# Joining the two program blocks of a Mamba-and-experts kernel, and fetching the experts' weights during the last scans

### What is the reference?

```python
# x1 = x + LN(ssm(LN(x)))
xg = rmsnorm(xn) @ in_proj_w; x_inner, gate = split(xg)
xc = causal_conv(x_inner * silu(gate), conv_w)         # 4 taps, 512 channels
dt = softplus(xc @ dt_w + dt_b); A = -exp(A_log); Bm = xc @ B_w; Cm = xc @ C_w
h[t] = exp(dt[t] * A) * h[t-1] + dt[t] * Bm[t] * xc[t] # 16 states of 512 channels
y[t] = sum_s h[t] * Cm[t] + D_skip * xc[t]; out = y @ out_proj_w
# x2 = x1 + LN(moe(LN(x1)))
top_v, top_i = top_k(x @ gate_w, 2); top_p = softmax(top_v)
expert_out = sum over chosen e of top_p * ((silu(x @ Wg[e]) * (x @ Wu[e])) @ Wd[e])
shared = (silu(x @ Sg) * (x @ Su)) @ Sd
```

### Which lines change?

Both blocks become one, so each engine goes from its scan part to its tile part by itself. For this the buffers of both parts share three arenas of SBUF and the same 8 PSUM banks. SyncE issues the weights of experts 0 to 4 in slots 6, 14, 22, 30 and 38 of the last scan loop and those of experts 5 to 7 after the last scan; the zero rows of the last 64 rows of each `Wd` come by a DMA. The zero rows behind each expert are written by SyncE with plain DMAs at row numbers from registers. For chunk 7 the ranks stand ahead of the shared expert's matmuls, and VectorE makes the table ahead of the shared expert's products; for chunk 6 the last step of the shared expert moves to slots 24 to 28 of the trailing loop. In every chunk the one-hot rows are made by two GpSimd operations where two of VectorE's were, two reductions become one, three Silu operations become one, and the residual is added in four pieces. The loads of `x1_scratch` for the end wait until 8 tiles are done.

Indentation that the change only shifts is left out of this diff, and so are renamed slot tables and renamed buffers.

```diff
+LATE = {("sd0", NCH - 2): SLOTS + 24, ("sd1", NCH - 2): SLOTS + 26, ("sd", NCH - 2): (SLOTS + 26, SLOTS + 28),
+        ("rank", NCH - 1): 52, ("sg0", NCH - 1): 53, ("sg1", NCH - 1): 55, ("sg2", NCH - 1): 57, ("e2", NCH - 1): 53, ("sg", NCH - 1): (55, 57, 59), ("sg_silu", NCH - 1): 60,
+        ("su0", NCH - 1): 60, ("su1", NCH - 1): 61, ("su2", NCH - 1): 63, ("sgs", NCH - 1): (SLOTS + 1, SLOTS + 1, SLOTS + 1),
+        ("sd0", NCH - 1): SLOTS + 3, ("sd1", NCH - 1): SLOTS + 5, ("sd", NCH - 1): (SLOTS + 5, SLOTS + 7)}
+def slot(table, name, c):
+    return LATE.get((name, c), table[name])
...
+    arena = sb("arena", [P, E * EW])
+    take = places(arena)
+    w_in = take(KD, 2 * DI)
...
+    hh = take(2, ND, CH)
...
+    def weights(e, x_):
+        n = NF - 1
+        o, m = x_ * EW, FI - n * P
+        if x_:
+            e.wait_ge(s_wt, 80 * x_)
+        e.dma_start(arena[:, o:o + KD * FI].rearrange("p (k n) -> p k n", k=KD), Wg[x_].rearrange("(k p) n -> p k n", p=P)).then_inc(s_wt, 16)
+        o += KD * FI
+        e.dma_start(arena[:, o:o + KD * FI].rearrange("p (k n) -> p k n", k=KD), Wu[x_].rearrange("(k p) n -> p k n", p=P)).then_inc(s_wt, 16)
+        o += KD * FI
+        e.dma_start(arena[:, o:o + n * DM].rearrange("p (k n) -> p k n", k=n), Wd[x_][0:n * P, :].rearrange("(k p) n -> p k n", p=P)).then_inc(s_wt, 16)
+        e.dma_start(arena[0:m, o + n * DM:o + NF * DM], Wd[x_][n * P:FI, :]).then_inc(s_wt, 16)
+        e.dma_start(arena[m:P, o + n * DM:o + NF * DM], zro[m:P, 0:DM]).then_inc(s_wt, 16)
+    def sp_weights(e, k):
+        if k == 6:
+            all_filled(e, list(PROJ), NCH - 1)
+            weights(e, 0)
+        if k == 14:
+            weights(e, 1)
+        if k == 22:
+            weights(e, 2)
+        if k == 30:
+            e.wait_ge(s_scan, (NCH - 1) * SLOTS)
+            weights(e, 3)
+        if k == 38:
+            all_filled(e, ["y0", "y1", "y2", "y3", "out0", "out1"], NCH - 2)
+            weights(e, 4)
+    def pad_rows(e):
+        e.wait_ge(s_pad, 1)
+        for x_ in range(E):
+            row = e.value_load(padi[0:1, x_:x_ + 1], min_val=0, max_val=SPARE - P)
+            e.dma_start(xs_d[bass.ds(row, P), :], zro[:]).then_inc(s_padd, 16)
...
@@ in pool_post
-                e.tensor_copy(ixf[:], ix[:, :, 0:TOPK]).then_inc(s_cr, 1)
+            e.tensor_copy(ixf[:], ix[:, :, 0:TOPK].rearrange("p j k -> p k j")).then_inc(s_ch, 1)
+            e.wait_ge(s_ch, 3 * c + 1)
+            each = [P, TOPK * J, E]
+            oh8 = oh[:].rearrange("p k j e -> p (k j) e")
+            e.tensor_tensor(oh8, iota_e[:].unsqueeze(1).broadcast_to(each), ixf[:].rearrange("p k j -> p (k j)").unsqueeze(2).broadcast_to(each),
+                            ALU.subtract).then_inc(s_ch, 1)
+            e.wait_ge(s_ch, 3 * c + 2)
+            e.tensor_scalar(oh8, oh8, 0.0, None, ALU.is_equal).then_inc(s_ch, 1)
@@ in dve_post
-            if k == 56:
-                e.wait_ge(s_cr, 4 * c + 3)
-                for kk in range(TOPK):
-                    i = e.tensor_tensor(oh[:, kk, :, :], iota_e[:].unsqueeze(1).broadcast_to([P, J, E]),
-                                        ixf[:, :, kk:kk + 1].broadcast_to([P, J, E]), ALU.is_equal)
-                i.then_inc(s_cr, 1)
...
@@ in the loops over the slots
+            if loop == NCH:
+                sp_post(e, 1, NCH - 1)
+                for x_ in (5, 6, 7):
+                    e.wait_ge(s_ht, NCH * SLOTS)
+                    weights(e, x_)
...
+                if loop == NCH - 1:
+                    sp_weights(e, k)
...
-            e.wait_ge(s_pad, 1)
-            for x_ in range(E):
-                e.indirect_dma_start(out=xs_d, out_offset=bass.IndirectOffsetOnAxis(ap=padi[:, x_:x_ + 1], axis=0),
-                                     in_=zro[:], in_offset=None).then_inc(s_padd, 16)
-            e.wait_ge(s_padd, 16 * E)
-            e.wait_ge(s_sc, 16 * J * TOPK * NCH)
...
-                    if loop == NCH + 1 and k == 4:
+                if loop == NCH and k == SLOTS - 1:
                         table_ends(e)
-                    if loop == NCH + 1 and k == 5:
                         table_tiles(e)
...
+    def sync_tiles(e):
+        pad_rows(e)
+        e.wait_ge(s_x1s, 16 * NCH)
+        e.wait_ge(s_shs, 16 * NCH)
+        e.wait_ge(s_sc, 16 * J * TOPK * NCH)
+        e.wait_ge(s_dn, E)
...
+    def pool_tiles(e):
+        e.wait_ge(s_tab, 1)
+        e.wait_ge(s_z, 16 * (E + 1))
+        e.wait_ge(s_padd, 16 * E)
+        e.wait_ge(s_sc, 16 * J * TOPK * NCH)
             for t in range(-2, NT + 1):
+            if t == 1:
+                e.wait_ge(s_shs, 16 * NCH)
...
+    def pe_tiles(e):
+        for b in range(NQ):
+            e.wait_ge(free[b], max(n for i, n in PLACE.values() if i == b))
+        e.wait_ge(s_tab, 1)
             pe_turn_in(e, 0)
```

More of the change, by code:

```diff
@@ L61, in bank_table @@
         for k in range(SLOTS):
[L62 to L63 removed]
+            for names, c, now in ((POST, loop - 2, SLOTS + k), (PROJ, loop + 1, k), (POST, loop - 1, k), (LEAD, loop + 2, k)):
+                turn += [(name, c) for name in names if 0 <= c < NCH and slot(names, name, c) == now]
     return {use: (i % NQ, i // NQ + 1) for i, use in enumerate(turn)}
@@ new lines, in pe_proj @@
+            q = k - PROJ[b]
+            if 0 <= q < KD:
+                if q == 0:
+                    room(e, b, c)
+                    if k == min(PROJ[name] for name in GATES + INNERS):
+                        all_emptied(e, ["xnT0", "xnT1"], c)
+                i = e.matmul(at(b, c)[:], w_in[:, q, d * P:(d + 1) * P], xnT[:, q, :], start=(q == 0), stop=(q == KD - 1))
+                if q == KD - 1:
+                    i.then_inc(fullsem(b, c), 1)
+            b = f"cv{d}"
+            for q in range(TAPS):
+                if k == PROJ[b] + THIRD[q]:
@@ L345, in pe_proj @@
+                    if q == TAPS - 1:
                         i.then_inc(fullsem(b, c), 1)
-                b = f"inner{d}"
-                q = k - PROJ[b]
-                if 0 <= q < KD:
+        for q in range(ND):
+            if k == PROJ["bT"] + THIRD[q]:
+                if q == 0:
+                    room(e, "bT", c)
+                    all_emptied(e, CONVS, c)
+                i = e.matmul(at("bT", c)[0:2 * NS, :], w_bc[:, q, :], xcs[:, q, :], start=(q == 0), stop=(q == ND - 1))
+                if q == ND - 1:
+                    i.then_inc(fullsem("bT", c), 1)
@@ new lines, in pe_proj @@
+        for m in range(ND):
+            b = f"dt{m}"
+            q = k - PROJ[b]
+            if 0 <= q < ND:
+                if q == 0:
+                    room(e, b, c)
+                    if k == min(PROJ[f"dt{x_}"] for x_ in range(ND)):
+                        all_emptied(e, CONVS, c)
+                i = e.matmul(at(b, c)[:], w_dt[:, q, m * P:(m + 1) * P], xcs[:, q, :], start=(q == 0), stop=(q == ND - 1))
+                if q == ND - 1:
+                    i.then_inc(fullsem(b, c), 1)
@@ new lines, in pe_post @@
+                    j, kk = 2 * h + q // ND, q % ND
+                    i = e.matmul(at(b, c)[:, (j % 2) * DM:(j % 2 + 1) * DM], xc[par][:, kk, j * P:(j + 1) * P], w_out[:, kk, :],
+                                 start=(kk == 0), stop=(kk == ND - 1))
+                    if q == 2 * ND - 1:
+                        i.then_inc(fullsem(b, c), 1)
+        for h in range(KD):
+            b = f"xfT{h}"
+            if k == slot(POST, b, c):
+                e.wait_ge(s_xf, J * (c + 1))
+                room(e, b, c)
+                for j in range(J):
+                    i = e.transpose(at(b, c)[:, j * P:(j + 1) * P], xf[:, j, h * P:(h + 1) * P], ident[:])
+                i.then_inc(fullsem(b, c), 1)
@@ new lines, in pe_post @@
+        for t, (i0, n) in enumerate(SIT):
+            b = f"sg{t}"
+            q = k - slot(POST, b, c)
+            if 0 <= q < KD:
+                if q == 0:
+                    room(e, b, c)
+                i = e.matmul(at(b, c)[0:n, :], w_sg[:, q, i0:i0 + n], xfT[:, q, :], start=(q == 0), stop=(q == KD - 1))
+                if q == KD - 1:
+                    i.then_inc(fullsem(b, c), 1)
+        for t, (i0, n) in enumerate(SIT):
+            b = f"su{t}"
+            q = k - slot(POST, b, c)
+            if 0 <= q < KD:
+                if q == 0:
+                    room(e, b, c)
+                i = e.matmul(at(b, c)[0:n, :], w_su[:, q, i0:i0 + n], xfT[:, q, :], start=(q == 0), stop=(q == KD - 1))
+                if q == KD - 1:
+                    i.then_inc(fullsem(b, c), 1)
@@ L376, in pe_proj @@
+        for h in range(2):
+            b = f"sd{h}"
+            for q in range(2):
+                if k == slot(POST, b, c) + q:
                     if q == 0:
                         room(e, b, c)
-                        if m == 0:
-                            emptied(e, "cv3", c)
-                    i = e.matmul(at(b, c)[:], w_dt[:, q, m * P:(m + 1) * P], xcs[:, q, :], start=(q == 0), stop=(q == ND - 1))
-                    if q == ND - 1:
```

(157 more changed lines are left out.)

2009 lines of the change are left out of this document (909 added, 1100 removed).

### What did one profiled run look like?

How to read it: one execution, slowest core, us unless ns; L and a number is a source line. 1 busy time by engine, 2 the same in 40 slices (tenths; PEclk the granted TensorE clock), 3 DMA queues, 4 the chain that set the end, 5 groups by cost and what they waited for, 6 DMA issues and landing times. The chain is left out here.

```text
span 1849.1 us, 23292 instructions
## 1 busy us (share of the span) xinstructions
PE 1594.4 (86%) x6828; PEld 1030.2 (56%) x6828; DVE 1172.0 (63%) x1953; ACT 859.0 (46%) x1498; POOL 1039.0 (56%) x1192
## 2 busy tenths in 40 slices
PE   5788798898998998998997685478999999999990
PEld 2344555554644645645555454356777777777770
DVE  1298999898999898998989993122222222222225
ACT  3566658567667567576575562111212212122124
POOL 0568778778778788788788872312222222222224
PEclk9899999999999999999999887689999999999996
DMA  3111112111211121111112111178212222122116
GB/s 94 47 35 47 47 45 84 64 55 43 70 52 47 64 59 46 64 58 53 52 47 69 41 46 47 58 257 260 35 32 33 33 35 33 33 35 33 33 30 187
DMA packets 82983, 115.65 MB, mean 63 GB/s; under 512 B 10992, under 2 KB 56912, under 8 KB 82864
## 3 DMA queue, kind: packets, MB, share of 16 engines
q1 hardware_dynamic: 61552, 81.33, 14.1%
q0 software_dynamic: 17088, 28.65, 7.7%
q10 hardware_dynamic: 4224, 4.19, 0.7%
HBM read 81.05 MB, written 33.10 MB: 62 GB/s over the span
## 5 line engine op out<-in xcount | busy, mean ns | idle before, releaser
L894 POOL TENSOR_TENSOR bb<-u,br 128x512 f32<-128x512 f32 x512 | 646.4, 1274 | 183.0 <-DVE hh L749 180.7
L615 ACT ACTIVATE bA<-dt,a_neg 128x512 f32<-128x512 f32 x512 | 353.5, 692 | 294.7 <-DVE hh L749 289.2
L480 PEld LDWEIGHTS bH<-ident,hh 128*128 128x128 f32 x2048 | 254.4, 146 | 304.0 <-issue 154.8
L480 PE MATMUL bH<-ident,hh 128*128 128x128 f32 x2048 | 324.6, 284 | 74.7 <-DVE hh L749 60.4
L749 DVE TENSOR_TENSOR_SCAN hh<-bA,bb 128x512 f32<-128x512 f32 x256 | 306.5, 1210 | 46.4 <-ACT bA L615 36.0
L749 DVE TENSOR_TENSOR_SCAN hh<-bA,hl,bb 128x512 f32<-128x512 f32 x256 | 322.5, 1271 | 17.7 <-ACT bA L615 17.7
L766 DVE SCALAR_TENSOR_TENSOR yT<-bH,bc,yT 128x512 f32<-128x512 f32 x360 | 262.8, 730 | 35.0 <-PE bH L480 34.4
L1260 POOL DMA_INDIRECT sum_scratch<-yt,xt x71 | 113.3, 1595 | 189.2 <-issue 151.5
L1295 ACT ACTIVATE sgm<-bG 128x352 f32<-128x352 f32 x142 | 58.1, 461 | 326.6 <-PE bG L1120 326.6
L1163 PE MATMUL bD<-w_d,hT 128*128 x852 | 198.4, 383 | 0.8 <-ACT hT L1301 0.8
L1254 POOL DMA_DIRECT2D xt<-expert_in_scratch x71 | 40.6, 572 | 273.3 <-PE bX L1152 191.4
(11 more groups left out here) (176 smaller groups left out, 1961.9 us busy)
## 6 DMA issues: line engine op xcount, KB each, us to landing
br<-b_scratch SPq DMA_DIRECT2D x128, 256.0 KB, 3.2
xt<-expert_in_scratch POOLq DMA_DIRECT2D x71, 132.0 KB, 2.4
w_g<-in_L_ffn_Wg_dram SPq DMA_DIRECT2D x8, 704.0 KB, 4.3
w_u<-in_L_ffn_Wu_dram SPq DMA_DIRECT2D x8, 704.0 KB, 6.1
w_d<-in_L_ffn_Wd_dram SPq DMA_DIRECT2D x8, 640.0 KB, 7.8
xp<-in_L_attn_x_dram SPq DMA_DIRECT2D x8, 512.0 KB, 4.9
xr<-in_L_attn_x_dram SPq DMA_DIRECT2D x8, 512.0 KB, 4.9
x_scratch<-xr SPq DMA_DIRECT2D x8, 512.0 KB, 3.2
```

The costliest lines, as they stand in the source:

```text
L480: i = e.transpose(bH[g % NH][:, q * P:(q + 1) * P], hh[:, (n - 1) % 2, q, d * P:(d + 1) * P], ident[:])
L615: e.activation(bA[g % NA][:], dt[c % 2][:, d, :], ACT.Exp, scale=a_neg[:, d, n:n + 1]).then_inc(s_a, 1)
L894: e.tensor_tensor(bb[:, k % NB, :], u[c % 2][:, d, :], br[:, n % NR, :], ALU.mult).then_inc(s_bb, 1)
```

### What were the times without the change?

| what | value |
| --- | --- |
| time, median of 3 runs | 1846.36 us (1845.48 to 1847.98) |
| the profiled execution, its own time | 1850.68 us |
| span of the trace | 1849.1 us |
| PE busy | 1594.4 us (86%) |
| DVE busy | 1172.0 us (63%) |
| POOL busy | 1039.0 us (56%) |
| ACT busy | 859.0 us (46%) |
| mean granted TensorE clock | 0.951 |
| end of the trailing work's scatters, start of the first gate matmul | 1184 us, 1212 us |

### What was predicted before the run?

No engine was taken as full: a chain from the last chunk's router to the first tile bounds the time. Its 26 us, 4 us for the shared step and 1 to 2 us each for gate and one-hot work: about 33, so 1813 us, range 1804 to 1824.

### Faster or slower?

Change in run time: -1.6%.

| | before | after |
| --- | --- | --- |
| time, median (lowest to highest, 4 runs each on one chip) | 1847.17 us (1845.48 to 1850.36) | 1820.3 us (1817.87 to 1820.9) |
| span of the profiled execution | 1849.1 us | 1819.1 us |
| mean granted TensorE clock | 0.951 | 0.955 |
| PE busy | 1594.4 us (86%) | 1600.4 us (88%) |
| DVE busy | 1172.0 us (63%) | 1157.1 us (64%) |

The ratio of the times is 0.9843, with a 95% interval of 0.9827 to 0.986: 26.9 us less. Its marks are the start of the last scan, of the router's matmuls for chunk 7, of the first gate matmul and the end of the last down matmul. (The gate matmuls multiply a tile of rows by its expert's `Wg`, the down matmuls by its `Wd`.)

What follows compares the result with a forecast made beforehand.

Steps and rivals of the forecast that it cites:

- The chain to the first gate matmuls of the tiles: Last chunk's router to first tile: first gate near 1186 us instead of 1212.04, set by TensorE's shared expert; 26 us less.
- the scatters' branch: Ranks first, then eight scatters from near 1165 us, issued by 1176; with landing and the first tile's load, about 1183 us.
- The one-hot work off VectorE in the scans gives 1 to 2 us: In the scans: taking the one-hot work off VectorE was claimed to gain 1 to 2 us.
- The last step of the shared expert for the chunk before the last: Chunk 6's last shared-expert step, over 5 us of matmuls, leaves the front of the trailing chain: 4 us gained.
- The tiles: At the start of the tiles: the first gate, 4.31 us before, meets a higher clock and gains 1 to 2 us.
- the wait of 4.03 us: Wait for a tile at 1271 us, from a full DMA system; about as much expected again from the x1 loads.
- The strongest way to the other side: Scans: five weight fetches, each filling DMA about 8.3 us, hold them up; 41 us lost, 1854 us; given little, slower 0.02.
- the main term: The chain from the last chunk's router to the first gate matmul, claimed 26 us shorter.

### Why the prediction's sum held and three of its terms did not

The main cause of the 26.9 us is that the chain from the last chunk's router to the first tile became shorter, by three moves: ranks ahead of the shared expert, zero rows by SyncE, weights fetched early. With all three undone and the single block kept, the kernel took 1847.05 us, as long as before (ratio 0.9994, 0.9984 to 1.0003); with them it takes 1820.3 us. One at a time, the old order of the last chunk cost 7.2 us, the zero rows on GpSimd 8.0 us, and the weights fetched behind the zero rows 7.0 us.

- **The chain to the first gate matmuls of the tiles: right.** The prediction put them at 1186 us in place of 1212.04 us, set by TensorE's own shared expert, with the scatters' branch some 3 us shorter. They came at 1188.46 us, behind ScalarE's last copy of the shared expert, with 1.4 us between the branches. The stretch from the router to the gate fell from 56.80 to 29.69 us, 27.1 us for a forecast of 26. In absolute time the gate is only 23.6 us earlier, since the scans in front of it got longer.
- **The step that failed: "The one-hot work off VectorE in the scans gives 1 to 2 us".** The sign was wrong. With the one-hot rows alone put back on VectorE, the kernel took 1811.01 us, 9.3 us less than with them on GpSimd; against three kernels that kept them on GpSimd and ran on the same chip, its last scan started 6.3 to 7.3 us earlier. VectorE was busy with 13.0 us of that work over the whole kernel before, and losing it bought nothing, because at that point of a chunk the next scan waits for ScalarE's decays, ScalarE's queue waits for GpSimd's sum of the one-hot rows, and GpSimd's queue got 0.85 us longer ahead of the sum (5.06 to 5.91 us from its copy of the indices). The prediction took part of VectorE's busy time as a gain and named no wait of the scans there.
- **The last step of the shared expert for the chunk before the last, moved out of the front of the chain, forecast at 4 us: mis-sized.** The stretch from the last scan to the router fell by 2.8 us. With the step alone put back, that stretch was 2.0 us longer, but the kernel took 1820.34 us, the same as with it moved: among the tiles one wait was shorter (2.39 us in place of 2.72 us) and the down matmuls behind it took 2.80 us in place of 4.48 us, which gave 2.0 us back. That this came of the moved step is not shown.
- **The tiles, forecast at 1 to 2 us from the first gate alone: mis-sized the other way.** From the first gate to the last down matmul the time fell by 6.5 us. The gate itself gave 1.7 us (4.31 to 2.63 us), within the forecast. The forecast left the wait of 4.03 us as it was; but waits for tiles fell from 6.0 to 2.7 us, and the down matmuls behind the longest wait from 5.33 to 4.48 us. With the three moves undone this stretch took 595.18 us, as before, so this gain comes with them and not with the joined block.
- **The strongest way to the other side, 41 us lost to scans held up by the weights' fetches: it did not come.** The rows of B that feed the scans land in 3.2 us, as before. The scans of the last chunk, beside which five fetches are issued, took 117.97 us with them and 118.71 us with all weights fetched behind the scans.

The forecast of 1813 us was 7.3 us too low, inside its range of 1804 to 1824 us. By the two traces, which differ by 30.0 us, the scans missed by 7.9 us (6.4 us lost, 1.5 us forecast as a gain), the shared step by 1.2 us, and the chain and the tiles gave some 6 us more than forecast; that makes 3.0 us. Most of the rest is that the traced execution of the kernel before took 4.3 us longer than the median from which the forecast started (1850.68 against 1846.36 us). So the mechanism of the main term was right, and the closeness of the sum was in part luck: an error in the tiles covered most of an error in the scans. Not all of the 6.4 us lost in the scans is explained by the one-hot rows: 0.5 us were there at the first scan, and one wait of a scan for GpSimd grew from 0.33 to 2.60 us in the third chunk and was still 2.45 us with the one-hot rows back on VectorE; its cause stays open.

### What carries over to other kernels?

Follow the waits before work is moved off a busy engine: if the freed engine waits at that place for a third one whose queue stands behind the engine that receives the work, the move costs time at each repetition (here the sum came 0.85 us later in each of six chunks, and the kernel was 9.3 us faster without the move). At a boundary between stages, list the branches that end at the first work of the next stage and shorten the longest, then the next; here each of three moves alone was worth 7 to 8 us, together 26.7 us. Taking away the block boundary without them shortened that stretch by 5.4 us, and the longer scans of the same kernel took it back.

### What did the runs show of the hardware?

The two one-hot comparisons of 128x32 stand at eight places of the kernel before. At six of them they ran beside GpSimd's 128x512 products and took 1.52 to 3.60 us together on VectorE; at the other two no product was running when they began, and they took 0.27 and 0.29 us. These are the longest, with two of the products beside it, and the two short ones:

```profile
978.37 3.60 DVE L713 TENSOR_TENSOR oh<-iota_e,ixf 128x32 f32<-128x32 f32 x2
979.32 1.28 POOL L894 TENSOR_TENSOR bb<-u,br 128x512 f32<-128x512 f32 x1
980.54 1.28 POOL L831 TENSOR_TENSOR u<-dt,xc 128x512 f32<-128x512 f32 x1
...
1101.08 0.27 DVE L713 TENSOR_TENSOR oh<-iota_e,ixf 128x32 f32<-128x32 f32 x2
...
1160.56 0.29 DVE L713 TENSOR_TENSOR oh<-iota_e,ixf 128x32 f32<-128x32 f32 x2 [0.45 <-POOL ixf L849]
```

The longest ended at 981.97 us, just behind a row of three products that ended at 981.82 us. The Trainium skill, "SBUF — State Buffer", section "SBUF: two separate sides", says that VectorE operations with two SBUF inputs and GpSimd's that read SBUF share one pair of ports under an exclusive lock, so that the later one waits for the whole instruction; these durations agree with that, though no run here took the lock apart from the rest. The same work took 0.29 + 0.38 us in two operations on GpSimd, and yet it was cheaper to leave it in VectorE's slower place, because VectorE had idle time there.

How long TensorE had been idle showed in its next matmuls. The eight matmuls of the first gate took 2.63 us where TensorE had last waited 0.7 us, 4.87 us where it had waited 3.11 us for the first tile, 5.05 and 5.06 us after 9.39 and 11.48 us, and 5.06 us after 24.08 us. The granted clock over the first of these groups was 1.00 (2.4 GHz), over the one after 3.11 us 0.52, and over those after 9.39 and 24.08 us 0.50 (1.2 GHz). In the kernel before they took 4.31 us after a wait of 29.70 us, less than after the shorter waits: there a second wait, for the weights, put them 2.88 us behind the transpose of the tile (1209.16 to 1212.04 us), and the clock rose while they ran (0.60 over the group). So with the single block a wait of 3.11 us or more for the first tile cost itself and 2.2 to 2.4 us more in the first gate. Among the tiles, the twelve down matmuls took 4.48 us behind a wait of 2.72 us, at a granted clock of 0.60, and 2.80 us behind one of 2.39 us, at 1.00.
